# The identity loaded by ScalarE's queue, and the first six tiles normalised, transposed and copied in halves

**Profiler page.** The page is one execution under the profiler, slowest core; times in us unless marked ns, Lnnn a source line. Parts: engine busy times, 40 slices in busy tenths (PEclk is TensorE's granted clock), DMA queues, the critical chain, the costliest instruction groups (busy, mean ns, idle before and its releaser), DMA issues.

```text
span 342.8 us, 5612 instructions; the slowest of 8 cores (341.8 to 342.8 us)
## 1 busy us (share of the span) xinstructions
PE 331.0 (97%) x1788; PEld 162.9 (48%) x1788; DVE 199.9 (58%) x372; ACT 115.9 (34%) x216; POOL 83.4 (24%) x52
## 2 busy tenths in 40 slices
PE   6799999999999999999999999999999999999994
PEld 6654555554444444444454444444444444444442
DVE  1535777730544443421445378787887878868884
ACT  1345543431000000221275243434434434524770
POOL 5004100001000000000112055252554534452563
PEclk9999999999999999999999999999999999999999
DMA  5999999954400000061143158766676665696417
GB/s 123 235 185 272 240 246 213 174 161 129 123 0 1 2 0 2 0 134 55 20 99 101 32 115 161 153 87 191 149 175 161 155 164 105 162 189 138 77 65 244
DMA packets 45020, 43.16 MB, mean 126 GB/s; under 512 B 34112, under 2 KB 34368, under 8 KB 44992
## 3 DMA queue, kind: packets, MB, share of 16 engines
q1 hardware_dynamic: 40624, 34.41, 41.3%
q0 software_dynamic: 4368, 8.39, 13.9%
HBM read 31.52 MB, written 8.39 MB: 116 GB/s over the span
## 4 chain that ended last, share of the span: by engine, by line
PE 88%; DMA 5%; issue 2%; POOL 1%; DVE 1%; ACT 1%; POOLq 1%; SPq 1%; DVEq 0%; ACTq 0%
PE psF L364 25%; PE psF L474 17%; PE psF L490 15%; PE psBF L510 12%; PE psBF L457 8%; PE psF L398 4%; DMA wv_sb<-wv 4%; PE psF L378 3%; PE psBF L348 2%; PE psF L510 2%; DMA AT_sb<-A_sb 1%; POOL outf L324 1%; ACT xnT L785 1%; POOLq L221 1%; DVE st L611 0%
## 5 line engine op out<-in xcount | busy, mean ns | idle before, releaser
L317 POOL TENSOR_TENSOR x1b<-x,bb_sb 128x1024 f32<-128x1024 f32 x15 | 35.2, 2350 | 164.3 <-DVE x L646 164.3
L490 PE MATMUL psF<-Vt,AT_sb 128*128 128x512 bf16 x272 | 61.3, 379 | 0.5 <-DMA AT_sb<-A_sb 0.5
L474 PE MATMUL psF<-xnT,QT 128*128 128x512 bf16 (+3 forms) x320 | 61.4, 347 | 0.0
L836 ACT ACTIVATE A_sb<-psF,st 128x1024 bf16<-128x1024 f32 (+7 forms) x24 | 20.6, 860 | 84.4 <-DVE st L615 79.0
L510 PE MATMUL psBF<-wqt_sb,xqT 128*128 128x512 bf16 x208 | 47.3, 379 | 0.3 <-DVE xqT L750 0.3
L474 PEld LDWEIGHTS psF<-xnT,QT 128*128 128x128 bf16 x320 | 30.2, 98 | 30.5
L364 PE MATMUL psF<-wv_sb,xnT 128*128 128x512 bf16 x192 | 43.4, 379 | 0.5 <-ACT xnT L785 0.5
L490 PEld LDWEIGHTS psF<-Vt,AT_sb 128*128 128x128 bf16 x272 | 25.9, 98 | 30.2 <-issue 1.0
L646 DVE SCALAR_TENSOR_TENSOR x<-psF,st,xr 128x512 f32<-128x512 f32 x32 | 23.3, 746 | 16.5 <-PE psF L490 16.2
L324 POOL TENSOR_TENSOR outf<-t,x1b 128x1024 f32<-128x1024 f32 x12 | 28.2, 2353 | 16.9 <-DVE t L676 16.9
L611 DVE TENSOR_REDUCE st<-psF 128x1 f32<-128x1024 f32 (+7 forms) x24 | 21.5, 911 | 18.5 <-PE psF L474 12.5
(11 more groups left out here) (75 smaller groups left out, 316.7 us busy)
## 6 DMA issues: line engine op xcount, KB each, us to landing
xbuf<-x SPq DMA_DIRECT2D x16, 512.0 KB, 10.2
xr<-x SPq DMA_DIRECT2D x16, 512.0 KB, 5.2
y<-outf SPq DMA_DIRECT2D x14, 512.0 KB, 3.4
wv_sb<-wv POOLq DMA_DIRECT2D x8, 256.0 KB, 16.6
wqT_sb<-wqT POOLq DMA_DIRECT2D x4, 512.0 KB, 26.7
wkT_sb<-wkT POOLq DMA_DIRECT2D x4, 512.0 KB, 29.9
wqt_sb<-wqt POOLq DMA_DIRECT2D x1, 2048.0 KB, 10.8
wsb_sb<-wsb SPq DMA_DIRECT2D x1, 512.0 KB, 5.2
```

The source lines that it names most:

```text
L317: g.tensor_add(x1b_of(h)[:], x1[h % 2][:], bb[:]).then_inc(sem["s_x1b"], 1)
L474: ins = te.matmul(psS[k][:, b:b + n], QT[:, kc * S + ti * 128: kc * S + (ti + 1) * 128], xnT[:, c0:c0 + n], start=(kc == 0), stop=(kc == K ...
L490: ins = te.matmul(psMM[:, sl * 512:(sl + 1) * 512], AT_sb[h % 2][:, jj, :], Vt[:, jj * D + sl * 512: jj * D + (sl + 1) * 512], start=(jj = ...
L836: s.activation(A_sb[i % 2][:, lo * 128:hi * 128], psS[k][:, 0:(hi - lo) * 128], AF.Exp, scale=1.0 / 32.0, bias=stt[:, 2:3], accum_out=stt[ ...
```

**Starting point.**

| what | value |
|---|---|
| median of 3 runs | 344.66 us |
| the profiled execution: its own time | 344.49 us |
| its span, first to last instruction, slowest core | 342.8 us |
| spans of the 8 cores | 341.8 to 342.8 us |
| TensorE busy | 331.0 us, 97% of the span |
| VectorE busy | 199.9 us, 58% |
| ScalarE busy | 115.9 us, 34% |
| GpSimd busy | 83.4 us, 24% |
| PE in the chain of work that ended last | 88% |
| DMA in that chain | 5%, of it 4% the loads of Wv |

**Computes.**

```
x = x + attn(layernorm(x))            # causal, one head of 1024 columns
x = x + ffn(layernorm(x))             # int8: rows of x scaled to +-127 and rounded,
                                      # times weight_q.T, times both scales, plus bias
attn(x): Q, K, V = x@Wq, x@Wk, x@Wv;  softmax(Q K^T / 32, masked) @ V
layernorm(x): (x - mean) / sqrt(var + 1e-5)
x: 8 x 2048 x 1024 f32, one 2048 x 1024 sequence for a core
```

**Patch.** The identity's load moves from the head of SyncE's queue to the head of ScalarE's program. For tiles 0 to 5 (`NTA` is 6) the normalisation, the transposes and the copy to `xnT` are each cut into two halves of 512 columns (four blocks), with one half in each PSUM half, and a semaphore count for each half (`pieces` counts them). A piecewise product waits for the half that it reads. The counts of idle turns fall, the order of the products of tiles 0 to 3 changes, and so does ScalarE's order of copies and reciprocal roots (`rstd`).

```diff
             if n > 0:
                 eng.wait_ge(sem[name], n)
+        def pieces(n):
+            return n + min(n, NTA)
         def wait_x(eng, t):
             eng.wait_ge(sem[f"d_x{t % NX}"], 16 * (t // NX + 1))
         def sync_program(sy):
-            sy.dma_start(ident[:], ident_h).then_inc(sem["d_ident"], 16)
             for t in range(NT):
                 if t in (4, 5):
                     sy.wait_ge(sem[f"d_wv{(4, 6)[t - 4]}"], 16)
                 if t >= NX:
-                    sy.wait_ge(sem["s_xn"], t - NX + 1)
+                    sy.wait_ge(sem["s_xn"], pieces(t - NX + 1))
                 sy.dma_start(xbuf[t % NX][:], x_h[t * 128:(t + 1) * 128, :]).then_inc(
                     sem[f"d_x{t % NX}"], 16)
...
         def tensor_program(te):
             def transposes(t):
-                te.wait_ge(sem["s_xn"], t + 1)
-                wait(te, "s_xnT0", min(t - 1, NTA))
+                if t < NTA:
+                    for hf in range(2):
+                        te.wait_ge(sem["s_xn"], 2 * t + hf + 1)
+                        wait(te, "s_xnT0", 2 * (t - 1) + hf + 1 if t > 0 else 0)
+                        for c in range(hf * KC // 2, (hf + 1) * KC // 2):
+                            ins = te.transpose(psT(hf)[:, c * 128:(c + 1) * 128],
+                                               xnbuf[t % 3][:, c * 128:(c + 1) * 128], ident[:])
+                        ins.then_inc(sem["s_trx"], 1)
+                    return
+                te.wait_ge(sem["s_xn"], pieces(t + 1))
+                te.wait_ge(sem["s_xnT0"], 2 * NTA)
                 wait(te, "s_xnT", t - 1 - NTA)
                 for c in range(KC):
                     ins = te.transpose(psT(t % 2)[:, c * 128:(c + 1) * 128],
...
                 te.wait_ge(sem[f"d_wv{sl * 4 + q}"], 16)
                 for t in tiles:
-                    te.wait_ge(sem["s_xnT0"], t + 1)
+                    te.wait_ge(sem["s_xnT0"], 2 * t + q // 2 + 1)
                     g = sl * NT0 + t
                     if q == 0:
                         bank_free(g)
...
                         ins.then_inc(sem["s_grp"], 1)
             te.wait_ge(sem["d_ident"], 16)
-            idle_turns(75)
+            idle_turns(52)
             transposes(0)
-            idle_turns(16)
+            idle_turns(8)
             first_values(0, 0, (0,))
-            idle_turns(18)
-            first_values(0, 1, (0,))
+            idle_turns(14)
             transposes(1)
-            idle_turns(15)
+            idle_turns(6)
             first_values(0, 0, (1,))
-            first_values(0, 1, (1,))
-            idle_turns(8)
+            first_values(0, 1, (0, 1))
+            idle_turns(4)
             transposes(2)
             first_values(0, 2, (0, 1))
-            first_values(0, 3, (0, 1))
-            for q in range(4):
+            for q in range(3):
                 first_values(0, q, (2,))
+            first_values(0, 3, (0, 1, 2))
             transposes(3)
-            first_values(1, 0, (0, 1, 2))
-            first_values(1, 1, (0, 1, 2))
+            first_values(1, 0, (0, 1))
             for q in range(4):
                 first_values(0, q, (3,))
-            first_values(1, 0, (3,))
-            first_values(1, 1, (3,))
+            first_values(1, 0, (2, 3))
+            first_values(1, 1, (0, 1, 2, 3))
             first_values(1, 2, (0, 1, 2, 3))
-            first_values(1, 3, (0, 1))
             transposes(4)
-            first_values(1, 3, (2, 3))
+            first_values(1, 3, (0, 1, 2, 3))
             for t in range(NT0, NT):
                 if t < NTA:
-                    te.wait_ge(sem["s_xnT0"], t + 1)
+                    te.wait_ge(sem["s_xnT0"], 2 * (t + 1))
                 else:
                     te.wait_ge(sem["s_xnT"], t + 1 - NTA)
                 group(2 * t)
...
             def normalize(t):
                 stt = st1[t % 4]
                 v.wait_ge(sem["s_rstd"], t + 1)
-                wait(v, "s_trx", t - 2)
-                v.tensor_scalar(xnbuf[t % 3][:], xbuf[t % NX][:], stt[:, 12:13], stt[:, 17:18],
-                                ALU.subtract, ALU.mult).then_inc(sem["s_xn"], 1)
+                wait(v, "s_trx", pieces(t - 2) if t > 2 else 0)
+                n = 2 if t < NTA else 1
+                for hf in range(n):
+                    cols = slice(hf * D // n, (hf + 1) * D // n)
+                    v.tensor_scalar(xnbuf[t % 3][:, cols], xbuf[t % NX][:, cols], stt[:, 12:13],
+                                    stt[:, 17:18], ALU.subtract, ALU.mult).then_inc(sem["s_xn"], 1)
             def copy_out(t):
-                v.wait_ge(sem["s_trx"], t + 1)
+                v.wait_ge(sem["s_trx"], pieces(t + 1))
                 v.tensor_copy(
                     xnT[:].rearrange("p (c s) -> p c s", s=S)[:, :, t * 128:(t + 1) * 128],
                     psBF[:].rearrange("p (q c u) -> p q c u", q=2, u=128)[:, t % 2]
...
             add_piece(NT - 1, LAST[2], 2 * NT + 1)
         def scalar_program(s):
+            s.dma_start(ident[:], ident_h).then_inc(sem["d_ident"], 16)
             s.wait_ge(sem["s_eps"], 1)
             s.activation(eps[:, 1:2], eps[:, 0:1], AF.Exp)
...
                     s.copy(grp_dst(*groups[g]), psQ(g % NQB)).then_inc(sem["s_evV"], 1)
             def copy_out(t):
-                s.wait_ge(sem["s_trx"], t + 1)
-                s.copy(xnT[:].rearrange("p (c s) -> p c s", s=S)[:, :, t * 128:(t + 1) * 128],
-                       psBF[:].rearrange("p (q c u) -> p q c u", q=2, u=128)[:, t % 2]
-                       ).then_inc(sem["s_xnT0"], 1)
+                for hf in range(2):
+                    cs = slice(hf * KC // 2, (hf + 1) * KC // 2)
+                    s.wait_ge(sem["s_trx"], 2 * t + hf + 1)
+                    s.copy(xnT[:].rearrange("p (c s) -> p c s", s=S)[:, cs,
+                                                                     t * 128:(t + 1) * 128],
+                           psBF[:].rearrange("p (q c u) -> p q c u", q=2, u=128)[:, hf, cs]
+                           ).then_inc(sem["s_xnT0"], 1)
             for t in range(NT0):
                 rstd(t)
-                if t < NT0 - 1:
-                    copy_out(t)
-            copy_values((0, 1))
-            copy_out(NT0 - 1)
-            copy_values((2, 3))
-            rstd(NT0)
-            copy_values((4, 5))
-            copy_out(NT0)
-            rstd(NT0 + 1)
-            copy_values((6, 7))
-            copy_out(NT0 + 1)
+                copy_out(t)
+            copy_values((0, 1, 2))
+            rstd(4)
+            copy_values((3,))
+            copy_out(4)
+            rstd(5)
+            copy_values((4, 5, 6, 7))
+            copy_out(5)
             rstd(NT0 + 2)
             for t in range(NT0, NT):
```

**Estimate beforehand.** TensorE, 97% busy, was taken as the bound, so only an earlier steady stream counts. Tile 4's first group at 32.6 or 32.2 instead of 32.67 us gains 0.1 to 0.5, middle 0.3 us: 344.3 us, range 343.4 to 345.3.

**Outcome.** About level: a run takes 0.32% more time than it did.

The changed kernel took 345.84 us in the median of 22 executions, the kernel before 344.75 us in as many beside it: ratio 1.0032, 95% interval [1.0022, 1.0042], so about 1.1 us slower.

A forecast was written before the change was run, and what follows sets the result against it.

The forecast's parts named there:

- Tile 2's transposes should so come 0.8 to 1.0 us earlier: At the start of TensorE's steady stream: earlier x loads (up to 0.40 us) and halving (about 0.4 us) start them sooner.
- the 0.4 us put down for them: Halves at the start: transposes begin about 0.4 us earlier, half of the 0.81 us normalisation.
- are on no path: Idle turns at the start, 75 cut to 52: they only fill the wait for tile 0, so no time was counted.
- TensorE would reach tile 4's transposes near 28.8 us and wait until 30.1 us.: At tile 4: 30.71 us less the lead, less four products, gives 28.8 us; TensorE then waits for the left half.
- The left half stands at 29.64 + 0.41 = 30.1 us, and the group starts at 32.6 us.: At tile 4: normalisation starts at 29.64 us; right half done 30.9, eight products 32.6 us; group previously started at 32.67 us.
- Tile 4's load up to 0.4 us earlier, the gain 0.1 to 0.5 us.: At tile 4: a load 0.4 us earlier starts its first group at 32.2 us; 0.3 us gained in the middle.
- The rival: Tile 4's load lands 1 us later; TensorE idles through it in full, giving 345.3 us; no separate chance stated.
- The 0.49 us gap ahead of tile 4's first group closes.: Ahead of tile 4's first group: eight products cover ScalarE's copy, which TensorE had awaited for 0.49 us.

**Why the prediction was wrong.**

The forecast was 344.3 us, 0.4 us faster than before, with a range of 343.4 to 345.3 us; measured were 345.84 us, 1.1 us slower.

**Main cause.** TensorE now reaches tile 4's transposes before tile 4 is there, on six of eight cores, and nothing fills the wait. Putting 12 idle turns ahead of these transposes, and nothing else, took the loss away: ratio 0.9999 [0.9984, 1.0014], where the change has 1.0032 [1.0022, 1.0042]. The new order opens that wait only in part: with four of the products put back ahead of the transposes four of eight cores still waited 0.82 to 1.30 us, and the ratio was 1.0019 [1.0007, 1.0030].

Most of the loss sits in some executions: in 11 of 21 the slowest core had a mean granted clock of 0.9955 or less, and these took 346.66 us, the other 10 took 345.15 us, and the kernel before 344.79 us. So 0.98 of the 1.15 us in the mean (11 x 1.87 / 21) come with a low clock; with the idle turns in the wait the slowest core had it in 2 of 11 executions. By a stricter mark, 0.9935 or less, it is 8 of 168 cores in the changed kernel, 2 of 88 with the turns in the wait, 1 of 96 with the order put back and none of 376 before.

How such a wait can cost was seen in two other kernels: with idle turns that need no identity, one core waited 1.89 us at tile 4, the clock then fell to half, and eight products took 3.33 instead of 1.89 us; with four more products behind the same wait, in the part of the kernel ahead of the late query groups run alone (the front), 9 of 32 cores had a lower mean clock (two of them seen at half behind the wait), against none of 72 with the wait as changed or filled.

**What stays open.** The changed kernel was traced once, and no such core was caught in it; nor does any of 40 cores of its front alone show one. So that its low clocks follow that wait is argued from the filled wait and from the longer one, not seen. The clock need not be all that the turns act on either: on three cores 0.66 to 1.92 us of waiting remained behind them, the executions without a low clock also gained (344.94 us beside 345.27 us of the kernel before, where the change has 345.15 beside 344.79), and in the front alone the turns won nothing (the slowest core 161.00 for 161.08 us). One core of a neighbouring kernel (the identity put back) lost its time at the end instead, by a transposing load that landed after 6.0 us, so some of the changed kernel's slow executions may have lost theirs there. And a second edit also took the loss away, idle turns that need no identity (1.0000 [0.9986, 1.0013]); why, with waits of up to 1.89 us left at tile 4, is not settled.

The steps of the prediction, one by one:

- *"Tile 2's transposes should so come 0.8 to 1.0 us earlier", as the identity leaves SyncE's queue and the halves start sooner.* Mis-sized. The x loads were issued 0.46 us earlier, about as said (1.07 for 1.53 us). The halves give less than the 0.4 us put down for them: where TensorE waits for tile 4, its transposes start 0.79 to 0.84 us behind the start of the normalisation instead of 1.07. And the identity, issued at 1.06 us as before, now landed with tile 0 at 5.0 to 7.0 us instead of 2.8 to 3.2 us; the prediction had not asked when it would land. The idle turns wait for it and stand ahead of tile 0's transposes, and ScalarE takes tile 1's reciprocal root only behind tile 0's copies. Tile 2's transposes came 0.4 us earlier in the mean (17.5 for 17.8 us) and spread over 16.2 to 18.5 us. The sentence that the turns "are on no path" was wrong: on the kernel before, moving the identity alone cost 1.2 us (ratio 1.0035 [1.0022, 1.0048]). In the changed kernel putting it back won nothing (1.0026 [0.9998, 1.0054]); why is open. Two of eight cores then had half clock at 10 to 14 us, but both still waited for tile 4 later.
- *"TensorE would reach tile 4's transposes near 28.8 us and wait until 30.1 us."* Right in kind: six of eight cores wait there, 0.22 to 1.75 us, against 0.62 and 0.78 us on two cores before (and 0.16 us on a third). The step that failed is to price such a wait only as idle time, which the load behind it hides; in the front alone it is indeed free as long as the clock stays up. Its price in the whole kernel, 1.0032 against 0.9999 with turns in it, was in no term of the sum.
- *The left half stands at 29.64 + 0.41 = 30.1 us, and the group starts at 32.6 us.* Mis-sized by 0.3 us. The first half of the normalisation took 0.56 us and TensorE started 0.24 us behind it, where the sum had 0.41 us in all. From the start of the normalisation to the first group it counts 2.96 us; the change took 3.21 to 3.29 us on the cores that wait there, the kernel before 3.03. So this step, a small gain in the sum, was a loss of 0.2 us.
- *Tile 4's load up to 0.4 us earlier, the gain 0.1 to 0.5 us.* Right in the mean of the cores (0.43 us earlier), wrong for the slowest: tile 4's statistics started at 25.2 to 28.0 us instead of 26.5 to 27.6 us, and the slowest core started tile 4's first group 0.61 us later. The sum was made on one core. In size this fits the 0.36 us that the better half of the executions lost, but it is not shown to be that loss: with idle turns that need no identity the slowest group started as late (33.56 us), and that kernel lost nothing. With the identity back on SyncE's queue tile 4's statistics started at 26.1 to 27.4 us, which points to the moved load for the spread.
- *The rival: tile 4's load 1 us later, with products now behind its transposes, 345.3 us.* It came true in small: on two cores tile 4 came 0.9 and 1.2 us later than on the same core before, and they waited 1.05 and 1.08 us. As a tail it was sized for one term, without the clock.
- *The 0.49 us gap ahead of tile 4's first group closes.* Right: no core shows it after. It was worth nothing, since eight products now stand behind the transposes, 1.72 us, where four and the gap took 1.52 us.

**What to carry to other kernels.**

Where eight cores each have their own loads, a change at the start is judged by the core whose load comes last, not by the mean: here, in one execution of each kernel, the mean start of tile 4's first group moved 0.25 us earlier and the slowest 0.61 us later. Work that is moved behind a wait in order to cover a later gap leaves the wait bare; a gap in TensorE's stream is priced at its length and, with some chance, at the half clock behind it, and a few idle turns in it can be worth more than the earlier arrival, as they were in this kernel. Before a small load is moved to another queue, ask with which large ones it will then be in flight, and who stands behind it.

**What the runs showed of the hardware.**

- A load of 32 KB issued at 1.06 us on its own queue landed 0.1 to 0.2 us behind a load of 512 KB issued at 1.07 us on another (on the eight cores 5.0 to 7.0 us against 4.8 to 6.8 us); ahead of it on the same queue it had landed at 2.8 to 3.2 us. With the identity alone moved it did so on seven of eight cores and landed 0.6 us ahead of the large load on one. The Trainium skill, in "DMA: Bandwidth & Descriptors", section "Queues, rings and completion order", says that a completion increment lands only after every earlier write of that DMA engine, across its queues. The landings behind the large load agree with it; no run here shows the mechanism.
- Half clock (0.50, the 1.2 GHz level) came behind waits of 1.73, 1.89, 2.11 and 2.27 us, for some 3.4 us; but cores that waited 1.75 us (the changed kernel), 1.92 us (the filled wait) and 1.93 us (the front as changed) at tile 4 kept 1.00. The same program falls or not from one execution to the next (8 of 168 cores of the changed kernel at a mean of 0.9935 or less, in 7 of 21 executions). The Trainium skill, "TensorE: Matmul & The Clock Gate", "Part 1: The HAM clock gate", lists two states of this gate, half rate and full; these stretches agree, with values between only where a stretch of 1 us holds an edge.
- Half clock cost nothing here where loads were awaited: with 49 of 80 cores at a mean clock of 0.9955 or less, and half clock at 11 to 22 us on five of the eight cores traced, the kernel with the independent idle turns took the time of the kernel before.
